# The last key's probabilities through memory, a reordered context product, and another order and choice in the routing tail

### What does this kernel compute?

```python
# layer 0, experts: 64 experts, the 8 best of each row, at most 128 rows each
logits = x @ gate_w.T
probs = softmax(logits, axis=-1)
topk_p, topk_i = top_k(probs, 8)
topk_p = topk_p / sum(topk_p, axis=-1, keepdims=True)
pos = place of each row within its expert            # cumulative count
g = silu(rows @ w_gate); u = rows @ w_up; y = (g * u) @ w_down
out = sum over the 8 choices of y[expert, pos] * topk_p

# layer 1, crossed attention
q, k, v = Q @ Wq.T + bq, ctx @ Wk.T + bk, ctx @ Wv.T + bv
attn = softmax(q k / sqrt(64)); out = (attn v) @ Wo.T + bo
```

### Which lines change?

In layer 1's crossed attention the transposes of the broadcast last column are left out. VectorE multiplies the four last-key columns by the inverse sums into `pcol` (128 x 4); ScalarE's queue stores them to a row of 512 numbers in memory, and after the turned probabilities have been copied, waits for the store and reads the row back onto all 128 partitions. The last block of each tile gets its own product, `mix_last`, which does the first half of the keys for two chunks before it waits for the second half's copy, and VectorE takes two chunks without the last key and adds it afterwards. In layer 0, the second-last tile's routing moves from the end of the attention into the routing functions, a second buffer `xr_last` holds the last tile's normalised rows, the choice is made by marking the eight best with -1, and the fourth expert's slots come after the first expert's gate and up products.

```diff
@@ layer 0, TensorE
             tile(turn=False, route=0)
-            turned_rows = turn_routed(pe, c)
             values()
-            router_logits(pe, c, turned_rows)
             project_out()
-            slot_positions(pe, c)
             return
 def route_pe(pe, c):
     turned = turn_routed(pe, c)
+    router_logits(pe, c, turned)
+    turned = turn_routed(pe, c, xr_last)
+    slot_positions(pe, c)
     router_logits(pe, c, turned)
     slot_positions(pe, c)
@@ experts_pe
-            for e in range(4):
+            for e in range(3):
                 slots_of(e, 0)
             turn(0, 0)
             gate_up(0, 0)
+            slots_of(3, 0)
             turn(1, 0)
@@ layer 0, VectorE: choice
             nc.vector.max(ranked, prob)
             dve.drain()
-            nc.vector.max_index(chosen_u, ranked, prob)
+            nc.vector.match_replace(marked, ranked, prob, -1.0)
+            dve.drain()
+            nc.vector.tensor_single_scalar(selb, marked, 0.0, ALU.is_lt).then_inc(s_sel, 1)
+            nc.vector.tensor_single_scalar(sel, marked, 0.0, ALU.is_lt)
             nc.vector.tensor_reduce(rsum, ranked, AX.X, ALU.add)
             dve.drain()
-            nc.vector.tensor_copy(wrest[:, 0:TOPK], chosen_u)
             nc.vector.reciprocal(rinv, rsum)
             dve.drain()
-            eqv = eq.rearrange("p (r e) -> p r e", r=TOPK)
-            nc.vector.tensor_tensor(eqv, iota64..., wrest..., ALU.is_equal)
-            dve.drain()
-            nc.vector.tensor_reduce(sel, eq.rearrange("p (r e) -> p e r", r=TOPK), AX.X, ALU.add)
-            dve.drain()
-            nc.vector.tensor_copy(selb, sel).then_inc(s_sel, 1)
@@ layer 0, VectorE: end of the attention, and routing
+                take_out()
                 normalise_routed(dve, TILES - 2)
-                take_out()
-                take_router_logits(dve, c)
-                choose_slots(dve, c)
                 for half_ in range(2):
                     add_to_x(TILES - 1, half_)
                 dve.drain()
                 nc.vector.tensor_copy(step, step).then_inc(s_end["attn0"], 1)
-                normalise_routed(dve, TILES - 1)
-                note_slots(dve, c, TILES - 2)
+                normalise_last(dve)
                 return
         def route_dve(dve, c):
-            take_router_logits(dve, c)
-            choose_slots(dve, c)
-            note_slots(dve, c, TILES - 1)
+            for i in (TILES - 2, TILES - 1):
+                take_router_logits(dve, c)
+                choose_slots(dve, c)
+                note_slots(dve, c, i)
@@ layer 1, crossed attention, TensorE
-                pe_transpose(pe, c, [p1[:, (rt + 1) * NCTX - 1:(rt + 1) * NCTX].broadcast_to([P, P]) for rt in range(4)])
                 for kc in range(2):
                     pe_transpose(pe, c, [p1[:, rt * NCTX + kc * P:rt * NCTX + (kc + 1) * P] for rt in range(4)])
...
+            def mix_last(turned):
...
+                wait(pe, s_tp_free, turned[0])
+                pair = [bank[PROJ + (c.proj.n + j) % 2] for j in range(2)]
+                for j in range(2):
+                    wait(pe, s_proj_free, c.proj.value(1 - j))
+                    product(pair[j], j, 0)
+                wait(pe, s_tp_free, turned[1])
+                for j in range(2):
+                    product(pair[j], j, 1).then_inc(s_proj, 1)
+                    c.proj.add()
+                for j in range(2, KD):
+                    def emit(to):
+                        product(to, j, 0)
+                        return product(to, j, 1)
+                    pe_project(pe, c, emit)
@@ VectorE
+                nc.vector.tensor_tensor(pcol, p1.rearrange("p (r n) -> p r n", n=NCTX)[:, :, NCTX - 1], inv[:, 0:4],
+                                        ALU.mult).then_inc(s_pcol, 1)
                 for rt in range(4):
-                    part = p1[:, rt * NCTX:(rt + 1) * NCTX]
+                    part = p1[:, rt * NCTX:rt * NCTX + 2 * P]
...
+            def last_key(b, i, j, rest):
+                last = ctx_last[:, bass.ds(i * SEQS + j * B + b, 1)]
+                return nc.vector.scalar_tensor_tensor(
+                    utv[:, j, :, b, :].rearrange("p (r m) n -> p r m n", r=4), plast[b % 2].rearrange("p (m n r) -> p r m n", n=S, r=4), last,
+                    rest.rearrange("p (r m) n -> p r m n", r=4), ALU.mult, ALU.add)
...
+            def take_last_mix(i):
+                b = SEQS - 1
+                for j in range(2):
+                    dve_take(dve, c, lambda src: nc.vector.tensor_copy(
+                        utv[:, j, :, b, :], src.rearrange("p (h n) -> p h n", h=H)))
+                probs_spread(b)
+                take_mix(b, i, (2,))
+                dve.drain()
+                for j in range(2):
+                    last_key(b, i, j, utv[:, j, :, b, :])
+                take_mix(b, i, (3,))
@@ ScalarE
+            def store_last_key(b, i):
+                c.p.add()
+                wait(act, s_pcol, c.p.value())
+                act.dma_start(plast_d[bass.ds(i * SEQS + b, 1), :].rearrange("o (p r) -> (o p) r", p=P), pcol).then_inc(s_plast_d, 16)
+                c.plast_d.add(16)
+            def spread_last_key(b, i):
+                wait(act, s_plast_d, c.plast_d.value())
+                act.dma_start(plast[b % 2], plast_d[bass.ds(i * SEQS + b, 1), :].broadcast_to([P, H * S])).then_inc(s_plast[b % 2], 16)
...
                 for b in range(SEQS):
-                    act_take(act, c, plast[b % 2])
+                    store_last_key(b, i)
                     turned(pT1)
+                    spread_last_key(b, i)
                     if b < SEQS - 1:
                         exps()
```

More of the change, by code:

```diff
@@ L92, in __init__ @@
         self.ctxT, self.ctxr = [Count(), Count()], [Count(), Count()]
+        self.plast_d, self.plast = Count(), [Count(), Count()]
 class Attention:
@@ L160, in build @@
         csum, vrest, vrestT, vrw_part = carve(work, 13312, KD * B, HD // 4, 2 * P, P)
-        router0, iota64, tokens, tri, ones = carve(arena, 32768, KD * EXPERTS, EXPERTS, TILES * 3, P // 2, P // 2)
+        router0, tokens, tri, ones = carve(arena, 32768, KD * EXPERTS, TILES * 3, P // 2, P // 2)
         (posm,) = carve(work, 2 * D, TILES * EXPERTS)
@@ L167, in build @@
             work, 3 * D, TILES * CAP // 2, TILES * CAP // 2, D, D, D, D, INTER, INTER, INTER, D, D)
[L168 to L171, removed]
+        (logit, prob, sel, ranked, wsel, marked, selb, cumb, xr, xr_last, xrT) = carve(
+            arena, 29696, EXPERTS, EXPERTS, EXPERTS, TOPK, EXPERTS, EXPERTS, EXPERTS // 2, EXPERTS // 2, D, D, D)
         selb, cumb, slotinfo, tri, ones = (b.bitcast(BF16) for b in (selb, cumb, slotinfo, tri, ones))
@@ L208, in build @@
         ctok, crow, negc = some(H), some(H), some(SEQS)
-        sums = restp[:, 0:SEQS]
+        sums, pcol = restp[:, 0:SEQS], some(4)
         w12, slots1 = some(TILES * TOPK1), some(TILES * TOPK1)
@@ L224, in build @@
         y_d = nc.dram_tensor("expert_results", (BLOCKS1 * P, D), F32, kind="Internal").ap()
+        plast_d = nc.dram_tensor("last_key_probs", (B, H * S), F32, kind="Internal").ap()
         vrw_d = nc.dram_tensor("rest_rows", (B, D), F32, kind="Internal").ap()
@@ L257, in build @@
         s_held = sem("held")
+        s_pcol, s_plast_d, s_plast = sem("last_key_ready"), sem("last_key_probs_written"), [sem("last_key_probs_even"), sem("last_key_probs_odd")]
         s_wmat, s_final = sem("expert_shares_ready"), sem("tile_final")
@@ L282, in build @@
         CROSS_TILE = CROSS_PROJ + SEQS * KD + 3
-        CROSS_TP = 3 * SEQS + 2 + H // 2
+        CROSS_TP = 2 * SEQS + 2 + H // 2
         def pe_project(pe, c, emit, banks=2):
@@ L316, in pe_turn_xn, with turn_routed @@
                 pe_project(pe, c, emit, banks)
-        def turn_routed(pe, c):
+        def turn_routed(pe, c, rows=xr):
             c.xr.add()
@@ L321, in turn_routed @@
             for part in range(2):
-                pe_transpose(pe, c, [xr[:, (part * 2 + j) * P:(part * 2 + j + 1) * P] for j in range(2)])
+                pe_transpose(pe, c, [rows[:, (part * 2 + j) * P:(part * 2 + j + 1) * P] for j in range(2)])
             return c.tp.value()
@@ L727, in emit, with product @@
                         return done
+                    pe_project(pe, c, emit)
+            def mix_last(turned):
+                b = SEQS - 1
+                c.ctxr[b % 2].add(16)
+                wait(pe, s_ctxr[b % 2], c.ctxr[b % 2].value())
+                def product(to, j, kc):
+                    at = kc * D + j * P
+                    return nc.tensor.matmul(to, ctxr[b % 2][:, at:at + P], pT1[:, kc * 4 * P:(kc + 1) * 4 * P],
+                                            start=(kc == 0), stop=(kc == 1))
+                wait(pe, s_tp_free, turned[0])
[11 more added lines that the diff above has]
+                        return product(to, j, 1)
                     pe_project(pe, c, emit)
@@ L763, in tile @@
```

(63 more changed lines are left out.)

### What does the profiler show before the change?

One profiled execution on the slowest core, in us unless ns is written; L12 is line 12 of the kernel. 1 busy time (PEld: TensorE's weight loads), 2 busy tenths in 40 slices (PEclk: granted clock), 3 DMA queues, 4 the chain that ended last, 5 costly groups with the idle time before them and its releaser, 6 DMA issues. The chain is left out here.

```text
span 2308.7 us, 48152 instructions
## 1 busy us (share of the span) xinstructions
PE 2183.6 (95%) x19151; PEld 1640.5 (71%) x19151; DVE 1070.8 (46%) x2908; ACT 346.7 (15%) x807; POOL 249.5 (11%) x298
## 2 busy tenths in 40 slices
PE   7999999999689999999977999999999999999798
PEld 6788888888578888888855676676666766555443
DVE  4665335444534444444424445454454544465623
ACT  0000011111011111111101212122212212121110
POOL 0000000000034333344320000000000000001102
PEclk9999999999799999999998999999999999998799
DMA  7234420000269999999984321311203213400134
GB/s 267 89 97 151 112 89 11 18 9 19 101 209 330 329 328 332 332 334 326 328 274 143 105 87 36 105 66 48 92 31 105 86 37 146 173 11 29 44 126 151
DMA packets 84432, 329.23 MB, mean 143 GB/s; under 512 B 11039, under 2 KB 11807, under 8 KB 74992
## 3 DMA queue, kind: packets, MB, share of 16 engines
q1 hardware_dynamic: 65456, 284.15, 34.5%
q0 software_dynamic: 16576, 39.50, 6.9%
q10 hardware_dynamic: 2304, 4.20, 0.5%
HBM read 278.04 MB, written 51.18 MB: 143 GB/s over the span
## 5 line engine op out<-in xcount | busy, mean ns | idle before, releaser
L627 PEld LDWEIGHTS psum<-work,arena 128*128 128x128 f32 x3072 | 354.4, 193 | 31.7 <-issue 30.8
L627 PE MATMUL psum<-work,arena 128*128 128x128 f32 x3072 | 355.0, 276 | 1.4 <-ACT work L1692 1.4
L391 PEld LDWEIGHTS psum<-work,arena 128*128 128x128 f32 x2560 | 292.6, 194 | 8.6 <-issue 8.2
L391 PE MATMUL psum<-work,arena 128*128 128x128 f32 x2560 | 294.0, 277 | 3.4 <-DMA arena<-in_q 2.2
L1813 POOL TENSOR_TENSOR small<-small 128x1 f32<-128x1 f32 x136 | 72.1, 530 | 1997.3 <-issue 892.9
L702 PE MATMUL psum<-work,arena 128*128 128x257 f32 x1024 | 234.0, 382 | 0.8 <-DVE arena L1358 0.8
L1567 ACT COPY work<-psum 128x512 f32<-128x512 f32 (+1 forms) x214 | 112.8, 553 | 791.1 <-PE psum L302 711.8
L725 PE MATMUL psum<-work 128*128 128x512 f32 x512 | 225.7, 594 | 6.0 <-ACT work L1567 5.3
L397 PE MATMUL psum<-arena,work 128*128 128x512 f32 x448 | 209.8, 622 | 2.8 <-issue 2.2
L702 PEld LDWEIGHTS psum<-work,arena 128*128 128x128 f32 x1024 | 190.7, 191 | 28.1 <-issue 1.2
L635 PE MATMUL psum<-arena,work 128*128 128x512 f32 x384 | 180.3, 605 | 2.0 <-DVE work L1309 2.0
(11 more groups left out here) (211 smaller groups left out, 2182.0 us busy)
## 6 DMA issues: line engine op xcount, KB each, us to landing
arena<-in_experts SPq DMA_DIRECT2D x64, 2304.0 KB, 9.7
expert_rows<-work SPq DMA_DIRECT2D x8, 2304.0 KB, 9.1
work<-in_ctxT SPq DMA_DIRECT2D x32, 514.0 KB, 4.1
work<-in_ctx SPq DMA_DIRECT2D x32, 512.0 KB, 3.7
work<-in_ctx_tail SPq DMA_DIRECT2D x32, 450.0 KB, 3.4
arena<-in_experts SPq DMA_DIRECT2D x8, 1024.0 KB, 15.3
arena<-in_qkv SPq DMA_DIRECT2D x1, 6144.0 KB, 19.1
work<-expert_rows SPq DMA_DIRECT2D x21, 256.0 KB, 2.7
```

The costliest lines, as they stand in the source:

```text
L391: done = nc.tensor.matmul(to[:, n * P:(n + 1) * P], w[:, j, at:at + P], src[:, j * P:(j + 1) * P], start=(j == 0), stop=(j == KD - 1))
L627: done = nc.tensor.matmul(to[:, n * P:(n + 1) * P], w[:, at:at + P], xgT[e % 2][:, j * P:(j + 1) * P], start=(j == 0), stop=(j == KD - 1))
```

### How long did it take before?

| | |
|---|---|
| time, median of 3 (lowest to highest) | 2293.89 us (2293.4 to 2301.66) |
| the profiled execution's own time | 2310.49 us |
| its span, and mean granted TensorE clock | 2308.7 us, 0.972 |
| TensorE busy | 2183.6 us, 95% |
| VectorE busy | 1070.8 us, 46% |
| ScalarE busy | 346.7 us, 15% |
| GpSimd busy | 249.5 us, 11% |
| DMA moved | 329.23 MB, 143 GB/s in the mean |

### What was expected?

The prediction took TensorE to bound the kernel nearly everywhere. Transposes 14, last-block product 8 and routing tail 9 us sum to 31, so 2293.9 - 31 = 2263 us, range 2252 to 2277.

### Did it help?

New time over old: 0.9922, so faster.

The changed kernel takes 2279.21 us (median of 5, 2277.41 to 2283.12) against 2293.89 us (median of 5, 2293.27 to 2301.66). The ratio is 0.9922, 95% interval 0.9904 to 0.9940, so 0.8% faster, about 18 us by the ratio and 15 by the medians. The profiled execution took 2283.12 us, its span is 2281.3 us.

A forecast was written before the change was run, and what follows sets the result against it.

The forecast's parts named there:

- The transposes left out, predicted 14 us: Crossed attention, 32 blocks: one transpose group of three, the one spreading the last key, goes, 0.44 us each, 14 us.
- The new product in each tile's last block, predicted 8 us: Crossed attention, each tile's last block: starting with half the keys hides ScalarE's copy; 8 x 1.0 = 8 us.
- the two crossed terms: Crossed attention: 14 us from the transposes left out and 8 us from the product in each tile's last block.
- the 22: Crossed attention's counted gain in us: 14 for transposes left out and 8 for the last blocks' new product.
- Two products are parked first: Crossed attention, last block: parking two products gives the transfers time before VectorE needs them; no separate size given.
- The routing tail, predicted 9 us: Layer 0's routing: values and projection go first, choice by marking, experts' weights load earlier; counted as 9 us.
- 6 us for the wait: Routing tail: values and projection no longer wait for the second-last tile's normalised rows, about 6 us of 6.66.
- 2 for the clock: Routing tail: the output projection, 9.68 us at a granted 0.69, gains 2 us from a clock that doesn't fall.
- twice 2 for the marking less 2 given back: Routing tail: marking saves about 2 us on each of the last two tiles; running their choices consecutively returns about 2.
- a clock that doesn't fall: Routing tail, output projection: without the wait before it TensorE's granted clock stays up, worth 2 us.

### Why the kernel got faster, by little more than half of what was predicted

Measured: the change makes the kernel faster, 2293.89 to 2279.21 us, ratio 0.9922 (0.9904 to 0.9940), a gain of 18 us by the ratio and 15 by the medians. The prediction said 2263 us, a gain of 31 us in three terms, with a range of 2252 to 2277. By the ratio the changed kernel takes 2276.0 us, just inside the range, and its median lies 2 us outside. The direction and the two places of the gain were right; of the three terms one held, one was too large and ended in a loss in one tile, and one came near its size by other parts than those counted.

**The main cause.** TensorE bounds the kernel, and the change takes work and waits off it at two places that add up. With the crossed attention's part alone the kernel had a ratio of 0.9953 to the kernel before (10.8 us), with the routing part alone 0.9969 (7.1 us), each known to 4 or 5 us; the sum, 17.9 us, is the ratio of both. In the traces the crossed stage went from 752.6 to 739.9 us and the routing tail from 45.6 to 38.8 us.

**The transposes left out, predicted 14 us: right.** The period of a block fell from 15.14 to 14.70 us, 0.44 us each, in 32 blocks. The transposes are listed with a mean of 278 ns each, 1.1 us for four, but they overlap; only the distance between the instructions around them gives the 0.44.

**The new product in each tile's last block, predicted 8 us: the step that failed first.** The prediction let the product start on the first half of the keys while the second half is copied, saving 0.8 us of wait and 0.2 us of the product itself in each of eight tiles. The mechanism was right and is needed. With the ordinary product put back the kernel took 2297.08 us, ratio 1.0005, no faster than before: the transfer that spreads the last key landed 5.5 us after its issue in the tile looked at, VectorE waited 5.17 us for it, both product banks were full, and TensorE waited for VectorE, 1.58 to 2.42 us in each tile. The sizes were off. The gap before the product fell from 2.52 to 1.41 us where 1.28 was expected, and the product grew from 7.13 to 7.29 us where it was to lose 0.2. A steady tile is thus 2.25 us shorter (92.90 to 90.65 us from last block to last block), where the two crossed terms made 2.75. That is some 4 us of the 22.

**The final tile was counted like the other seven.** It has no next tile's queries between the last product and the output heads' matmuls, so whatever VectorE adds late is waited for in full. "Two products are parked first" was argued for TensorE's banks; the adding of the parked ones afterwards was priced at nothing. There VectorE waits 1.35 us for the transfer and then does four adds; TensorE waits 2.93 us where it waited 0.84, and the heads after it run slowly, 8.87 against 7.21 us, at a granted clock of 0.81 against 1.00. From the start of the last block's product to the output projection the final tile went from 15.09 to 19.02 us. These 3.9 us were the largest single miss: the crossed stage gained 12.7 us in the trace where 22 were counted.

**A cost that wasn't foreseen at all.** The probabilities come back with the rows' order turned, so VectorE reads every fourth number, 16 bytes apart, and the instruction takes 1.14 us for 0.75. A kernel that reads the same numbers in order, with the same work but the last key's terms added to other heads and rows, took 0.75 us for it; TensorE's last wait fell to 1.36 us, the heads ran in 7.21 us, and the crossed stage was 736 us instead of 740; that kernel's ratio was 0.9881 (0.9855 to 0.9908). About 4 us of the shortfall are thus shown, and 3.2 of them are the final tile's: its 19.02 us became 15.79. So the slower read is the main part of what the final tile lost, not a further loss beside it. The Trainium skill, page "SBUF — State Buffer", section "Door 1: The DMA port swizzle", says that SBUF gives its full rate to consecutive accesses within one line of 16 bytes and that each access that crosses to a new line is paid for; the 1.14 against 0.75 us, with one number read of each line, agree with it.

**The routing tail, predicted 9 us: 7.1 measured, by other parts.** The prediction's terms, 6 us for the wait, 2 for the clock, twice 2 for the marking less 2 given back, make 10 and not the 9 that it counted. The wait of 6.66 us for normalised rows went. Between the values' parts TensorE still waits 2.66 us for VectorE, which first finishes the notes of an earlier tile; even so the output projection starts 7.4 us earlier, counted from the projection before it (18.69 us became 11.31). The forecast "a clock that doesn't fall" failed: in the changed kernel's trace the projection behind the wait took 10.02 us at a granted 0.71, where 9.68 us had been needed before. The choice gave nothing either: the marking is faster, 0.86 us from ranking to choice where it was 3.1, but from the end of the projection to the experts there were 17.1 us where there had been 16.8, probably because the two tiles' choices now stand in a row; no run took them apart.

The same 2.66 us of wait left the clock at 1.00 and the projection at 7.17 us in both executions of the kernel that reads in order, and slowed it, to 10.15 and 10.04 us, in two other kernels. All of them run the same instructions up to there, so the edit can hardly be the cause; no one kernel was traced both ways, though. So 2 to 3 us hang on how the wait falls, and a forecast should not book them. The Trainium skill, page "TensorE: Matmul & The Clock Gate", section "Part 1: The HAM clock gate (the "warmup" mystery)", says that how many matmuls run slowly at a kernel's start differs from run to run of one kernel; no run here shows that for one kernel, but the five traces, of kernels alike up to there, differ in this way.

**What a pair of profiles would have told wrongly.** The two spans differ by 27 us, near the forecast 31. But self attention 1, which the change doesn't touch, was 209.4 us in the one and 196.3 in the other, and lay between 192 and 209 us over seven traces.

Left open: why the kernel that reads in order is 9 us faster than the change by the ratios when its crossed stage shows 4 and the projection's clock 3. The intervals are as wide as the remainder. Left open too is whether the step of 16 bytes or the nesting of the read costs VectorE the time.

### What carries over to other kernels?

Price work on a pipelined TensorE by the distance between its neighbours in the chain, not by the mean duration of the instruction. When a transfer takes the place of on-chip work, go through every instance of its consumer, above all the last tile, where no other work stands behind which its latency can hide, and look at the step with which the result will then be read. Compare stages at fixed points over several traces before giving a difference to the change: untouched stages differed by up to 17 us.

### What did the runs show of the hardware?

- A read of f32 in SBUF in steps of 16 bytes took VectorE 1.14 us for 128 x 512 against 0.75 us in order, whether the other operand lay in PSUM (1139 and 746 ns) or in SBUF (1142 and 749 ns).
- A row of 2 KB read back to all 128 partitions (256 KB) landed a median of 4.3 us after its issue, where reads of 256 KB without repetition, on SyncE's queue, had a median of 2.7 us; the store of the 2 KB took 1.4 us.
- After one and the same wait of 2.66 us, TensorE's next 32 matmuls took 7.17 us in two executions and 10.0 to 10.2 us in three.
- Within one execution, after eight waits of 1.58 to 2.42 us at the same place, the next eight matmuls took 3.70 us six times and 5.40 us twice, behind waits of 1.93 and 2.09 us and not behind the longest.
